# Node stage shared between VectorE and ScalarE, and tiles of the late stages kept across stages

**Profiler page.** How to read it: one execution, slowest core, us unless ns; L and a number is a source line. 1 busy time by engine, 2 the same in 40 slices (tenths; PEclk the granted TensorE clock), 3 DMA queues, 4 the chain that set the end, 5 groups by cost and what they waited for, 6 DMA issues and landing times. The chain is left out here.

```text
span 5812.1 us, 62070 instructions
## 1 busy us (share of the span) xinstructions
PE 3361.7 (58%) x18569; PEld 2099.4 (36%) x18569; DVE 3065.2 (53%) x6448; ACT 1731.8 (30%) x5389; POOL 3364.0 (58%) x3365
## 2 busy tenths in 40 slices
PE   4895846777777778777355554434433334333343
PEld 3774634444444444443244443222222222222222
DVE  2776844999989989898588884000000000000015
ACT  1443434666656656665122221000000000000012
POOL 1675777666656666666111102777777777777730
PEclk7665567888878888888688886666666666666676
DMA  4334454333333333334111111333333333333332
GB/s 135 94 96 118 130 140 124 99 101 104 103 92 101 103 99 104 100 99 106 45 36 36 36 35 58 104 102 103 102 103 102 103 102 103 103 103 102 103 91 71
DMA packets 296935, 551.43 MB, mean 95 GB/s; under 512 B 110762, under 2 KB 170264, under 8 KB 296141
## 3 DMA queue, kind: packets, MB, share of 16 engines
q0 software_dynamic: 163328, 427.37, 26.8%
q1 hardware_dynamic: 133288, 120.32, 7.6%
HBM read 508.33 MB, written 38.98 MB: 94 GB/s over the span
## 5 line engine op out<-in xcount | busy, mean ns | idle before, releaser
L646 POOL DMA_INDIRECT loc_rows<-proj_rows,loc_src x1568 | 1570.2, 1001 | 897.9 <-issue 557.0
L1353 POOL DMA_INDIRECT gcn_rows<-x_scaled_rows,gcn_src x1568 | 1526.5, 974 | 605.7 <-issue 605.4
L1389 PE MATMUL gcn_psA<-gcn_rows,gcn_sel 128*48 128x256 f32 x3136 | 681.5, 614 | 1236.3 <-issue 1197.1
L1440 DVE TENSOR_TENSOR sums<-sums,gcn_psT 128x96 f32 x196 | 50.0, 255 | 1846.8 <-PE gcn_psT L1376 1846.8
L1389 PEld LDWEIGHTS gcn_psA<-gcn_rows,gcn_sel 128*48 128x48 f32 x3136 | 333.0, 195 | 1477.6 <-issue 1477.6
L1407 ACT COPY gcn_part<-gcn_psA 112x256 f32<-112x256 f32 x196 | 72.9, 372 | 1959.5 <-PE gcn_psA L1389 1959.5
L740 PE MATMUL loc_psA<-loc_rows,loc_sel 128*48 128x261 f32 x3136 | 534.4, 498 | 128.9 <-ACT loc_part L930 125.7
L1215 DVE TENSOR_TENSOR_SCAN loc_h<-loc_decay,loc_state,loc_psB 128x250 f32<-128x250 f32 x800 | 542.4, 720 | 15.2 <-ACT loc_decay L954 7.6
L911 ACT ACTIVATE loc_rows<-loc_rows 128x64 f32<-128x64 f32 x1960 | 499.9, 334 | 0.5
L788 PE MATMUL loc_psY<-loc_hc,ident 128*128 128x500 f32 x800 | 478.6, 684 | 13.4 <-DVE loc_hc L1251 13.4
L740 PEld LDWEIGHTS loc_psA<-loc_rows,loc_sel 128*48 128x48 f32 x3136 | 248.9, 156 | 385.9 <-issue 263.3
(11 more groups left out here) (260 smaller groups left out, 5875.1 us busy)
## 6 DMA issues: line engine op xcount, KB each, us to landing
loc_dstrow<-dst_sel_d SPq DMA_DIRECT2D x392, 96.0 KB
loc_rows<-proj_rows,loc_src POOLq DMA_INDIRECT x1568
gcn_rows<-x_scaled_rows,gcn_src POOLq DMA_INDIRECT x1568
proj_rows<-tab_rows SPq DMA_DIRECT2D x10, 634.8 KB
loc_tscore<-target_scores SPq DMA_DIRECT2D x392, 2.2 KB
tab_xt<-xT_d SPq DMA_DIRECT2D x10, 625.0 KB
loc_xrows<-x_d SPq DMA_DIRECT2D x10, 625.0 KB
loc_xr<-ordered_rows SPq DMA_DIRECT2D x25, 250.0 KB
```

The source lines that it names most:

```text
L646: pool.indirect_dma_start(rows[:, s % SLOTS, k, 0:ROW], None, S.proj, bass.IndirectOffsetOnAxis(ap=src[:, s * KB + k:s * KB + k + 1], axis ...
L1353: pool.indirect_dma_start(rows[:, s % SLOTS, k, :], None, S.x1d, bass.IndirectOffsetOnAxis(ap=src[:, s * KB + k:s * KB + k + 1], axis=0)). ...
L1389: last = nc.tensor.matmul(lane, sel[:, s % 4, k], rows[:, s % SLOTS, k], start=(k < 2), stop=(k >= KB - 2))
```

**Old kernel.**

- time, median of three runs: 5809.53 us
- time of the profiled execution: 5813.86 us
- its span in the trace: 5812.1 us
- node stage: about 2880 to 3566 us
- GCN stage: about 3578 to 5602 us
- output stage: about 5604 us to the end
- VectorE (DVE) busy in the span: 3065.2 us (53%)
- ScalarE (ACT) busy in the span: 1731.8 us (30%)
- TensorE (PE) busy in the span: 3361.7 us (58%)
- GpSimd (POOL) busy in the span: 3364.0 us (58%)
- granted TensorE clock, node stage (3000 to 3300 us): 0.84
- VectorE busy in that stretch: 246.13 of 300 us
- ScalarE busy in that stretch: 65.50 of 300 us

**Task.**

```python
def _forward(x, edge_index, ...):                   # layer 0
    ...
    h_local = elu((agg + x) + gat_b)                # agg: attention sums over the edges
    h_local = _layer_norm(h_local, ln_local_g, ln_local_b)
    ...
    h_attn = _layer_norm(x + y[inv], ln_global_g, ln_global_b)   # y: scan over ordered nodes
    gate = sigmoid(h_local @ wl.T + h_attn @ wg.T)
    h = gate * h_local + (1.0 - gate) * h_attn
    ff = relu(h @ ff1_w.T + ff1_b) @ ff2_w.T + ff2_b
    return _layer_norm(h + ff, ln2_g, ln2_b)

def _L1_gnn_ref(x, edge_index, W, b, gamma, beta):  # layer 1
    ...
    norm = dinv[src] * dinv[dst]                    # dinv = rsqrt(in-degree + 1)
    msg = (x @ W)[src] * norm[:, None]              # self loops included
    out = segment_sum(msg, dst) + b
    out = (out - mean(out, 0)) * rsqrt(var(out, 0) + eps) * gamma + beta
    return relu(out)

x1  = _layernorm(x + layer0(x))
out = _layernorm(x1 + layer1(x1))
```

**Change tried.** In the node stage, the centring of the GLOBAL, FORWARD and LAST norms, which was (row - mean) * rstd on VectorE, becomes row * rstd + away on ScalarE, where away = -mean * rstd is made by VectorE in one more small operation. x1d = x1 * dinv is made by ScalarE. The negative part of the ELU, a minimum with zero on VectorE, becomes a rectified -pre on ScalarE, whose exponential takes the scale -1. The LOCAL norm stays on VectorE.

The edge lists of the GCN stage are loaded in the node stage. The weights, column vectors, column scales and the first four groups of x1 of the output stage are loaded while the GCN stage gathers. The output stage holds four slots of x1 in place of two, and norms in place.

```diff
 # nodes_block, sync
+                sp.dma_start(L.src[:, :], A.src_cols).then_inc(edges_in, 16)
+                sp.dma_start(L.rel[:, :].bitcast(I32), A.dst_cols).then_inc(edges_in, 16)
                 sp.dma_start(ff1_b[:, :], A.ff1_b).then_inc(weights_in, 16)
                 sp.dma_start(vecs[:, :, :], A.rowvecs.partition_broadcast(TP)).then_inc(weights_in, 16)
...
 # nodes_block, scalar
+                def centre(at, out, t):
+                    for j in range(G):
+                        last = act.activation(out[:, j], t[:, j], ACT.Identity, scale=rstd[:, at, j:j + 1], bias=away[:, at, j:j + 1])
+                    return last
...
                         if not (isinstance(i, int) and i + 1 >= GROUPS):
                             slices(i + 1, False)
+                    if on(ENTER) or on(FEED):
+                        hold(act, first_roots, i + 1)
+                    if on(ENTER):
+                        last = centre(GLOBAL, ha[:, u % 2], ha[:, u % 2])
+                    if on(FEED):
+                        last = centre(FORWARD, f, f)
+                    if on(ENTER) or on(FEED):
+                        last.then_inc(centred, 1)
...
                     if on(ENTER):
                         act.wait_ge(pre_ready, i + 1)
+                        act.activation(low[:, :, :], pre[:, :, :], ACT.Relu, scale=-1.0).then_inc(low_ready, 1)
                         act.activation(pos[:, :, :], pre[:, :, :], ACT.Relu)
-                        act.activation(low[:, :, :], low[:, :, :], ACT.Exp).then_inc(elu_ready, 1)
+                        hold(act, low_ready, i + 1)
+                        act.activation(low[:, :, :], low[:, :, :], ACT.Exp, scale=-1.0).then_inc(elu_ready, 1)
...
+                    if on(FEED):
+                        g, feed = i - FEED, (u - FEED) % 2
+                        if later(i, FEED + 2):
+                            hold(act, stored[feed], (g - feed) * 24)
+                            hold(act, x1_turned, g - 1)
+                        hold(act, last_roots, i + 1)
+                        centre(LAST, x1[:, feed], f).then_inc(x1_made, 1)
+                        hold(act, x1_made, g + 1)
+                        for j in range(G):
+                            last = act.activation(x1d[:, feed, j], x1[:, feed, j], ACT.Copy, scale=dinv[:, (u - FEED) % 4, j:j + 1])
+                        last.then_inc(x1_ready, 1)
 # nodes_block, vector
+                    return v.scalar_tensor_tensor(away[:, first:end], mv[:, first:end, :, 0], -1.0, rstd[:, first:end], ALU.mult, ALU.mult)
...
-                        centre(GLOBAL, hag, hag)
-                    if on(FEED):
-                        centre(FORWARD, f, f)
...
-                        v.tensor_tensor(hag, hag, vec(LG_G), ALU.mult)
...
+                    if on(ENTER):
+                        hold(v, rows_used, i + 1)
+                        link(v.tensor_tensor(pre[:, :, :], pre[:, :, :], xg, ALU.add))
+                        v.tensor_tensor(pre[:, :, :], pre[:, :, :], vec(GAT_B), ALU.add).then_inc(pre_ready, 1)
+                    if on(ENTER) or on(FEED):
+                        hold(v, centred, i + 1)
                     if on(FEED):
-                        link.need()
                         link.note(v.tensor_tensor(f[:, :, :], f[:, :, :], vec(L2_G), ALU.mult))
                     if on(ENTER):
-                        hold(v, rows_used, i + 1)
-                        link.note(v.tensor_tensor(pre[:, :, :], pre[:, :, :], xg, ALU.add))
+                        link(v.tensor_tensor(hag, hag, vec(LG_G), ALU.mult))
                         link.note(v.tensor_tensor(hag, hag, vec(LG_B), ALU.add))
-                        link.need()
-                        link(v.tensor_tensor(pre[:, :, :], pre[:, :, :], vec(GAT_B), ALU.add))
-                        v.tensor_scalar(low[:, :, :], pre[:, :, :], 0.0, None, ALU.min).then_inc(pre_ready, 1)
...
-                        centre(LAST, x1[:, feed], f)
...
-                            last = v.tensor_scalar(x1d[:, feed, j], x1[:, feed, j], dinv[:, (u - FEED) % 4, j:j + 1], None, ALU.mult)
-                        last.then_inc(x1_ready, 1)
 # gcn_pass, sync
-                sp.dma_start(src[:, :], A.src_cols).then_inc(setup_in, 16)
-                sp.dma_start(rel[:, :].bitcast(I32), A.dst_cols).then_inc(setup_in, 16)
+                sp.dma_start(L.w[:, :, :], A.gcn_w.rearrange("(k p) n -> p k n", p=128)).then_inc(setup_in, 16)
+                sp.dma_start(L.vec[:, :, :], A.colvecs).then_inc(setup_in, 16)
+                sp.dma_start(L.dinv[:, :], S.dinv.partition_broadcast(128)).then_inc(setup_in, 16)
+                for q in range(L.SLOTS):
+                    sp.dma_start(L.x1[:, q], L.by_group(S.x1, q)).then_inc(setup_in, 16)
...
-                pool.wait_ge(setup_in, 32)
...
-                v.wait_ge(setup_in, 32)
 # output_block, sync
+                for q in range(GROUPS):
+                    sp.wait_ge(y_ready, q + 1)
+                    sp.dma_start(L.by_group(out, q), x1[:, q % L.SLOTS]).then_inc(stored[q], 16)
+                    if q + L.SLOTS < GROUPS:
+                        sp.wait_ge(stored[q], 16)
+                        sp.dma_start(x1[:, q % L.SLOTS], L.by_group(S.x1, q + L.SLOTS)).then_inc(x1_in, 16)
 # output_block, vector
-                v.wait_ge(dinv_in, 16)
...
+                    rows = x1[:, q % L.SLOTS]
+                    if q >= L.SLOTS:
+                        v.wait_ge(x1_in, 16 * (q - L.SLOTS + 1))
...
+                        v.tensor_tensor(both, both, psT[:, c % 2], ALU.add).then_inc(added, 1)
```

More of the change, by code:

```diff
@@ L1286, in local_block, with gcn_pass @@
         M.close()
-def gcn_pass(nc, A, S, K):
+def gcn_pass(nc, A, S, K, L):
     SLOTS = 5
@@ L1298, in gcn_pass @@
         base_i = M.sb("base_i", [1, NSB], I32)
-        src = M.sb("src", [EP, NSB * KB], I32)
-        rel = M.sb("rel", [EP, NSB * KB])
+        src, rel = L.src, L.rel
         rows = M.sb("rows", [EP, SLOTS, KB, D])
@@ L1341, in _ @@
                 rounds(sp, body)
+                sp.wait_ge(setup_in, 16 * (3 + L.SLOTS))
             @block.gpsimd
             def _(pool):
-                pool.wait_ge(setup_in, 32)
                 def body():
@@ L1457, in gcn_pass, with nodes_block @@
         M.close()
-def nodes_block(nc, A, S, K):
+def nodes_block(nc, A, S, K, L):
     G = 2
@@ L1507, in nodes_block @@
         mv = M.sb("mv", [TP, 5, G, 2])
-        var, rstd, half, square = (M.sb(n, [TP, 5, G]) for n in ("var", "rstd", "half", "square"))
+        var, rstd, half, square, away = (M.sb(n, [TP, 5, G]) for n in ("var", "rstd", "half", "square", "away"))
         GLOBAL, DEGREE, FORWARD, LOCAL, LAST = range(5)
@@ L1514, in nodes_block @@
         GAT_B, LL_G, LL_B, LG_G, LG_B, L2_G, L2_B, FF2_B = range(8)
-        weights_in, rank_ready = (M.sem(n) for n in ("weights_in", "rank_ready"))
+        weights_in, rank_ready, edges_in = (M.sem(n) for n in ("weights_in", "rank_ready", "edges_in"))
         stored = [M.sem(f"stored{i}") for i in range(2)]
@@ L1527, in nodes_block @@
         link_v, ticks = (M.sem(n) for n in ("link_v", "ticks"))
+        first_roots, last_roots, centred, low_ready, x1_made = (
+            M.sem(n) for n in ("first_roots", "last_roots", "centred", "low_ready", "x1_made"))
         def hold(eng, sem, value):
@@ L1586, in _ @@
                 turns(sp, turn)
+                sp.wait_ge(edges_in, 32)
                 sp.wait_ge(stored[0], 48 * ((GROUPS + 1) // 2))
@@ L1728, in _ @@
                 link = Link(v, link_v)
+                link(v.memset(mv[:, :, :, :], 0.0))
                 v.wait_ge(weights_in, 96)
@@ L1768, in turn @@
                         g = i - FEED
+                        if later(i, FEED + 1):
+                            hold(v, x1_made, g)
                         link(v.tensor_tensor(f[:, :, :], h[:, feed], vec(FF2_B), ALU.add))
@@ L1779, in turn @@
                     if on(ENTER) or on(FEED):
-                        roots(GLOBAL if on(ENTER) else FORWARD, LOCAL if on(FEED) else FORWARD)
+                        roots(GLOBAL if on(ENTER) else FORWARD, LOCAL if on(FEED) else FORWARD).then_inc(first_roots, 1)
                     if on(ENTER):
@@ L1828, in turn @@
                     if on(ENTER) or on(FEED):
-                        roots(LOCAL if on(ENTER) else LAST, LAST + 1 if on(FEED) else LAST)
+                        roots(LOCAL if on(ENTER) else LAST, LAST + 1 if on(FEED) else LAST).then_inc(last_roots, 1)
                     if on(ENTER):
                         centre(LOCAL, hlg, hlg)
[L1832 to L1836, removed]
-                        centre(LAST, x1[:, feed], f)
-                    if on(ENTER):
                         link.need()
@@ L1841, in turn, with output_block @@
                         v.tensor_tensor(hlg, hlg, vec(LL_B), ALU.add).then_inc(normed, 1)
-                    if on(FEED):
-                        link.need()
-                        for j in range(G):
```

(60 more changed lines are left out.)

**Estimate beforehand.** The prediction took each node-stage turn as a chain through three engines, with late stages waiting for data. Its terms, 31 + 8 - 4 - 2 + 12 + 27 = 72 us saved, gave 5737 us, between 5712 and 5768.

**Effect.** The edit saved 1.3% of the run time.

The changed kernel takes 5737.49 us (median of three runs, 5737.15 to 5739.7), against 5809.53 us before: 72.0 us less. The ratio is 0.9873, with a 95% interval from 0.9859 to 0.9887. Its profiled execution took 5737.49 us, with a span of 5735.7 us.

The account below looks back on a forecast made before the run.

Parts of the forecast that it names:

- The chain of the node stage: Node stage, exponent to mixed rows: two centrings (1.3 us) and the minimum (0.55) leave, 0.4 us is added; 1.4 us a turn.
- ScalarE's slices: Node stage: ScalarE does four slices in 1.55 us while VectorE makes the local rows, so VectorE should not wait.
- x1 off VectorE: Node stage, behind the mixed rows: x1 moves to ScalarE beside TensorE's feed-forward products, hidden by the next 2.79 us wait.
- The last turns: End of the node stage: more hand-offs take 3 us off the 34 us gained over 25 groups.
- The rest of the turn: Node stage, behind the mixed rows: the ELU's extra ScalarE operation, about 0.6 us, and x1 are hidden by the next wait.
- Its start: Start of the node stage: the edge lists now stand among its weights, which costs 4 us.
- The gathers: GCN stage: the first gather no longer waits for edge lists, 8 us gained; 8 MB requested beside the gathers may cost 2.
- The output stage: Output stage: first scaling comes 12 us sooner without the wait for column scales; VectorE's three waits for x1, 26.9 us, go.
- The way to slower: Node stage: each ScalarE hand-off lies on the chain, a turn grows 3 us net, kernel takes 5843 us; slower given 0.03.

**Why the prediction was right.**

The forecast was 5737 us, from a sum of 72 us, and 72.0 us were measured. The causes are two, about equal. First, in the node stage VectorE's work between ScalarE's exponent and the mixed rows (the gated sum that TensorE multiplies next) lies on a chain through three engines, and the two norm centrings left it: with those two put back alone, the kernel took 5767.95 us in place of 5737.49. Second, the late stages no longer wait for their data: with the late tiles alone and the node stage of before, it took 5771.76 us, against 5808.55 us for the kernel before beside it.

The mechanism was right; that the sum came out to the tenth of a microsecond is luck. Its terms were off by up to 4 us, and the misses cancel: in the two traces the node stage gave 35.1 us for the 31 forecast, the first gather 7.0 for 8, the loads beside the gathers cost nothing for 2, the output stage gave 35.6 for 39, and the node stage's start lost 5.3 for 4. The median of the kernel before alone lay between 5808.55 and 5813.66 us in three sets of runs.

Step by step:

- **The chain of the node stage, 1.4 us a turn.** The forecast took 1.3 us of centring and 0.55 us of minimum off the stretch from the exponent to the mixed rows, and put 0.4 us on it. The stretch fell by 1.34 us (10.19 to 8.85). Its parts were sized a little differently: the centrings are worth 1.3 us (10.15 with them back), the minimum 0.46 (9.31 with it back), and the additions, as what is left over, 0.4 us. Those are one small operation for the offset and a less dense order: the product with the denominators and the next sum on the same rows now follow each other directly and start 0.83 us apart; before, an operation on other rows stood between them, and each of the three started 0.6 us behind the last. The forecast had each turn closed by a wait of 2.79 us for the exponent. That fits three turns in four (2.1 to 2.8 us before the change); in the fourth, in which the program's loop begins again, VectorE waited 0.15 us already before.
- **ScalarE's slices.** The forecast sized a slice from four rectified slices in 1.55 us. With a scale and an offset read for each row they took 0.59 to 0.61 us each, and the four 2.1 us. In the Trainium skill, "ScalarE: Activation LUTs", section "What ACT_TABLE_LOAD costs", an activation with one such operand takes 280 ns and 0.833 ns an element, and each further operand about 93 ns; the estimate by it is 586 ns for 256 elements, and the trace agrees (means of 586, 592 and 610 ns for the three norms). The half microsecond missed cost nothing: from the moment the offset was made, VectorE had other rows to work on for 2.6 us, and ScalarE was done after 2.2 us.
- **x1 off VectorE, nothing.** With the last centring and the scaling of x1 put back on VectorE, the kernel took 5739.39 us, 1.9 us more. This was as much work as in the two first centrings, which were worth 30.5 us. The place of the work in the turn decides, not the engine's busy time.
- **The last turns, 3 us lost to hand-offs.** The forecast took 34 us for 25 turns (25 times its 1.4 us would be 35) and 3 us off, 31 in all. From the first turn to the last the trace gained 35.9 us (681.8 to 645.9), and the stage as a whole 35.1 us, so outside the turns only 0.8 us were lost.
- **The rest of the turn, nothing.** Here the forecast missed a part: the rest of the turn fell too, by 0.32 us (18.84 to 18.52), some 5 us of the stage. All of it lies in TensorE's first feed-forward product: from its first matmul to its last it took 5.65 us before and 5.34 us after, with a granted clock of 0.64 and 0.67 over it; with the two centrings put back on VectorE it took 5.68 us at 0.64, and the rest of the turn 18.90 us. The product begins at the lower clock level (matmuls of 622 ns) and ends at the higher (372 ns); before the change it took about 6.2 and 5.2 us in turns that follow each other, at 0.58 and 0.70. So where the time went is shown. That the clock came back sooner because TensorE waits less for the mixed rows (7.35 us before, 6.00 us after in the turns shown) is argued, since no run held the clock fixed. The two centrings thus gave 1.67 us in each of these turns (29.04 to 27.37), more than their own 1.3 us.
- **Its start, 4 us lost.** The two traces show 5.3 us (18.2 to 23.5). In six traces with the lists requested among the weights the start took 21.9 to 23.5 us, and 20.9 us in one with the lists requested three turns later, so the lists cost between 1 and 5 us; part of the 5.3 us is spread between executions.
- **The gathers: 8 us sooner, 2 us slower.** They came 7.0 us sooner. The loads beside them cost nothing: 2001.6 us from the first to the last gather against 2002.9, with 187 GB/s in the first 100 us in place of 110. By the profile it is the issue that paces them: GpSimd starts one gather each 1.25 us (median), before and after, and of the 598.4 us that it sat idle in front of them in the changed kernel, 598.1 us ended with nothing that it had waited for.
- **The output stage: 12 and 27 us.** VectorE's wait in front of its first scaling fell from 16.11 to 6.27 us, 9.8 us and not 12: the forecast left 4 us for the first product (3.7 us, at the lower of the two clock levels, 1.2 GHz: the granted clock of that stretch is 0.50), but nothing for the 2.6 us in front of that product, at the barrier of the new stage. The rest fell by 25.8 us. With two slots of x1 in place of four, 25.6 us came back.

The way to slower, ScalarE's hand-offs on the chain, did not come about. It needed VectorE to stand idle while ScalarE centres, and the gate, which stands behind the centrings, to come late. VectorE has 2.6 us of work on other rows beside 2.1 us of centring, and the gate is made 2.8 us before VectorE takes it up.

**What to carry to other kernels.**

Before moving work off a busy engine, find in one turn of the timeline where that engine waits and who waits for it. What was worth moving here is the work between the wait that ends last and the result that another engine lacks: 1.3 us a turn at that place gave 30.5 us, and as much at another place gave 1.9. The move to the slower engine was free because the first engine had other rows to work on for the time of the hand-off. And where a stage issues requests at a steady pace and leaves the transfers idle, as the gathers here do, try to fetch the next stage's data beside it: here that cost nothing that shows.

**What the runs showed that was not expected.**

Between the first and the last gather, 1568 gathers took from 1998.5 to 2003.1 us in eight traces, whatever was read beside the first of them: 7 MB more in the first 100 us did not show.

Each copy of the ranks by GpSimd in the node stage grew from a median of 392 to 631 ns. It is off the chain. In the first two turns it took 182 to 196 ns, with no VectorE operation running beside it. In every later turn, in both kernels, it ended 43 to 46 ns after the end of a VectorE operation beside it, a sum or product that reads two tiles. Before the change it mostly began 0.33 us into that operation, after it 0.10 us into one, since VectorE's operations stand in another order now. This suggests that the copy waits for that operation to end; no run moved the copy to test it. With the two centrings, x1 and its scaling, or the minimum put back on VectorE alone, the median stayed at 631 to 632 ns, so none of these by itself is the cause.
